# Routing and row scatter inside the second attention's loop, and experts that add their rows straight into the output

## The diff under test

`norm_and_route` and `combine` are gone. In `attention_1` each tile, once its output is added, is stored to `out`, normalised, turned, gated and routed within the loop, in steps put between the steps of the next tile, on all four engines; GpSimd scatters the tile's rows twice (once for each chosen expert). Each expert has a region of 4096 rows of its own, so that a row's place is known at once; a row carries its token number, its first expert and its weights in four further columns. `x_slots`, filled with zeros during the first attention, grows from 9984 x 256 to 34816 x 260. The first slot's weights are loaded and split within the last tile. `slot_tables`, a short stage, derives each slot's expert and start. `experts` decodes a row's weight and token on VectorE, adds the bias `b2`, scales the rows, and GpSimd adds them into `out` by two indirect DMAs per slot that accumulate. The eight subtractions of a slot stay on GpSimd.

```diff
 # attention_0
-    FILLS = 8
-    fill = NS * SLOT * C // P // FILLS
+    FILLS = 26
+    fill = SLOT_ROWS * ROW // P // FILLS
 # attention_1, GpSimd
+            def scatter(n):
+                pool.wait_ge(row_ready, n + 1)
+                pool.sem_inc(pool_passed, 1)
+                for a in range(2):
+                    pool.indirect_dma_start(out=x_slots, out_offset=bass.IndirectOffsetOnAxis(ap=pos[:, a:a + 1], axis=0),
+                                            in_=row[:, :], in_offset=None).then_inc(row_free, 16)
...
                     second_part(n, c)
+                if last is not None:
+                    scatter(last)
+                    pool.wait_ge(row_free, last * 32 + 32)
+                    pool.sem_inc(row_taken, 1)
 # attention_1, TensorE
+            def turn_norm(n):
+                pe.wait_ge(norm_ready, n + 1)
...
+                for k in range(KC):
+                    last = nc.tensor.transpose(PS_N[:, P * k:P * k + P], row[:, P * k:P * k + P], ident)
+                last.then_inc(norm_turned, 1)
+            def gate_logits(n):
+                pe.wait_ge(norm_copied, n + 1)
+                for k in range(KC):
+                    last = nc.tensor.matmul(PS_G, normT[:, k, :], wg_t[:, k, :], start=(k == 0), stop=(k == KC - 1))
+                last.then_inc(logits_ready, 1)
+            def places(n):
+                pe.wait_ge(hits_ready, n + 1)
+                nc.tensor.matmul(PS_C, before_me, hits, start=True, stop=False)
+                nc.tensor.matmul(PS_C, ones, hsum, start=False, stop=True).then_inc(prefix_ready, 1)
...
                 for c in range(LAG, CH):
                     values(n, c - LAG)
+                    if c == LAG and prev is not None and next_turns:
+                        gate_logits(prev)
...
                     if c == CH - 1 and next_turns:
+                        if prev is not None:
+                            pe.wait_ge(gate_step, prev * GATE_STEPS + 1)
                         count_fails(n + 1, 1 - b)
                     turn(n, b, c)
                 values(n, LAG)
+                if prev is not None and next_turns:
+                    pe.wait_ge(fails_step, n + 2)
+                    places(prev)
                 values(n, LAG + 1)
                 for c in range(CH):
                     if c >= CH - LAG and next_turns:
                         turn(n + 1, 1 - b, c - (CH - LAG))
+                    if c == CH - 1 and scores_too:
+                        turn_norm(n)
                     if scores_too:
                         scores(n + 2, c)
 # attention_1, VectorE
+            def normalise(n, b):
+                ch = Chain(dve, ln_step, n * LN_STEPS + 1)
+                dve.wait_ge(o_done, n + 3)
+                ch.link(nc.vector.bn_stats(stats, tok[b]))
+                ch.link(nc.vector.bn_aggr(mv, stats))
...
+                for _ in range(ROOT_STEPS):
+                    ch.link(nc.vector.scalar_tensor_tensor(out=root, in0=rstd, scalar=rstd, in1=var, op0=ALU.mult, op1=ALU.mult))
+                    ch.link(nc.vector.tensor_scalar(root, root, -0.5, 1.5, op0=ALU.mult, op1=ALU.add))
+                    ch.link(nc.vector.tensor_tensor(out=rstd, in0=rstd, in1=root, op=ALU.mult))
+                dve.wait_ge(row_taken, n + 1)
+                nc.vector.tensor_scalar(row[:, 0:C], tok[b], mv[:, 0:1], rstd, op0=ALU.subtract, op1=ALU.mult).then_inc(norm_ready, 1)
...
+            def route(n):
+                dve.wait_ge(logits_ready, n + 1)
+                ch.link(nc.vector.tensor_tensor(out=logit, in0=PS_G, in1=bg_t, op=ALU.add))
+                ch.link(nc.vector.max(best, logit))
+                ch.step(nc.vector.max_index(where, best, logit))
...
+                nc.vector.tensor_tensor(out=hits, in0=hit[0], in1=hit[1], op=ALU.add).then_inc(hits_ready, 1)
+            def place(n):
+                dve.wait_ge(prefix_ready, n + 1)
...
+                nc.vector.tensor_tensor(out=row[:, R_DIFF:R_DIFF + 1], in0=first, in1=row[:, R_SECOND:R_SECOND + 1],
+                                        op=ALU.subtract).then_inc(row_ready, 1)
...
-                    take_top(n + 2, b, between=lambda: add_output(n, b, r * 16 + 16))
+                    take_top(n + 2, b, {CH // 2: lambda: finish_tile(n, b, r * 16 + 16)})   # add_output, then normalise
+                    route(n)
                     weigh(n + 2, b)
+                    place(n)
 # experts, GpSimd
+            def second_parts(s, b, last=None):
                 for n in range(PIECES):
+                    raw, hi, lo = weight_part(e_parts[b], n)
                     pool.wait_ge(w_hi_ready, s * PIECES + (n + 1))
+                    nc.gpsimd.tensor_tensor(out=lo, in0=raw, in1=hi.bitcast(F32), op=ALU.subtract).then_inc(w_split, 1)
+                    if n == 3 and last is not None:
+                        add_rows(last, b)
+            def add_rows(s, b):
+                pool.wait_ge(o_scaled, s * SQ + SQ)
+                if not isinstance(s, int) or s > 0:
+                    pool.wait_ge(added, s * (16 * SQ))
+                pool.sem_inc(added_seen, 1)
+                for t in range(SQ):
+                    pool.indirect_dma_start(out=out, out_offset=bass.IndirectOffsetOnAxis(ap=token[b][:, t:t + 1], axis=0),
+                                            in_=yr[b][:, t, :], in_offset=None, compute_op=ALU.add).then_inc(added, 16)
 # experts, VectorE
+            def decode(s, at, b):      # four small operations on the rows' four columns, then:
...
+                dve.wait_ge(added_seen, s + 1)
+                nc.vector.tensor_copy(token[b], tokenf).then_inc(decoded, 1)
...
-                nc.vector.tensor_copy(yr[b], ps[:, PS_O:PS_O + 2, :].rearrange("p k c -> p (k c)")[:, 0:SQ * C]
-                                      ).then_inc(o_copied, 1)
+                nc.vector.tensor_tensor(out=yr[b], in0=ps[:, PS_O, :].rearrange("p (t c) -> p t c", c=C),
+                                        in1=b2_t[b].unsqueeze(1).to_broadcast([P, SQ, C]), op=ALU.add).then_inc(o_copied, 1)
+                dve.wait_ge(o_copied, s + 2)
+                for t in range(SQ):
+                    nc.vector.tensor_scalar(yr[b][:, t, :], yr[b][:, t, :], share[b][:, t:t + 1], None, op0=ALU.mult).then_inc(o_scaled, 1)
```

More of the change, by code:

```diff
@@ L95, in build @@
         eps = sb("eps", [P, 2])
-        weight = sb("weight", [P, TT, 2])
-        position = [sb(f"position{a}", [P, TT], U32) for a in range(2)]
+        row = sb("row", [P, ROW])
+        gate = sb("gate", [P, 136])
+        owner = sb("owner", [P, NS])
         slot_expert = sb("slot_expert", [P, NS], I32)
+        slot_base = sb("slot_base", [P, NS], I32)
         ps = ctx.enter_context(nc.psum_tensor("ps", [P, 8, 512], F32))
         group_norm_and_qkv(nc, ctx, ps, big, cst, eps, negt, x, wqkvT, t_col, t_row, consts, qk_scr)
-        attention_0(nc, ctx, ps, big, cst, negt, qk_scr, x_slots)
+        attention_0(nc, ctx, ps, big, cst, negt, qk_scr, x_slots, out)
@@ new lines, in build @@
+        attention_1(nc, ctx, ps, big, extra, cst, row, gate, q1_scr, tok_scr, q_parts, k_parts, v_parts, w_parts, wg, bg, x_slots, out,
+                    e_parts, weight_part, load_weights, w_loaded, w_hi_ready, w_split)
+        slot_tables(nc, ctx, ps, big, cst, gate, owner, slot_expert, slot_base)
+        experts(nc, ctx, ps, big, cst, owner, slot_expert, slot_base, b1, b2, x_slots, out, e_parts, h_parts, x_parts,
+                weight_part, load_weights, w_loaded, w_hi_ready, w_split)
@@ L898, in attention_1, with take @@
     PER = CH // PARTS
+    def take(n, dt=None, at=[0]):
+        a = gate[:, at[0]:at[0] + n]
+        at[0] += n
+        return a.bitcast(dt) if dt else a
+    normT = cst[:, C_GROUP:C_GROUP + KC * P].rearrange("p (k s) -> p k s", k=KC)
+    iota, before_me = cst[:, C_IOTA:C_IOTA + NE], cst[:, C_BEFORE:C_BEFORE + P]
+    hsum = take(NE)
+    wg_t, bg_t = take(KC * NE).rearrange("p (k e) -> p k e", k=KC), take(NE)
+    stats, mv, var, root, rstd = take(6), take(2), take(1), take(1), take(1)
+    logit, best, where = take(NE), take(NE), take(NE, U32)
+    wheref, hit, hits, picked = take(2), [take(NE) for _ in range(2)], take(NE), [take(NE) for _ in range(2)]
+    posf, pos = take(2), take(2, U32)
+    diff, ratio, both, first = take(1), take(1), take(1), take(1)
+    ROOT_STEPS = 3
+    LN_STEPS, GATE_STEPS, PLACE_STEPS = 6 + 3 * ROOT_STEPS, 6, 8
+    PS_N, PS_G, PS_C = (ps[:, PS_F, a:b] for a, b in ((P, 3 * P), (8, 8 + NE), (16, 16 + NE)))
     def sem(n):
         return ctx.enter_context(nc.semaphore("a1_" + n))
+    row_taken = sem("row_taken")
+    gate_loaded, row_free, ln_step, norm_ready = sem("gate_loaded"), sem("row_free"), sem("ln_step"), sem("norm_ready")
+    norm_turned, norm_copied, logits_ready, gate_step = sem("norm_turned"), sem("norm_copied"), sem("logits_ready"), sem("gate_step")
```

(143 more changed lines are left out.)

313 lines of the change are left out of this document (146 added, 167 removed).

## The program it belongs to

```python
x = x + conv_attention(group_norm(x))          # layer 0: 8 heads over 4096 positions
t = to_tokens(x)                               # 4096 tokens of 256 channels
t = t + _L1_attn_ref(_ln_t(t), ...)            # top 32 of 4096 scores, softmax over them, times v
t = t + _L1_ffn_ref(_ln_t(t), ...)

def _L1_ffn_ref(x, Wg, bg, W1, b1, W2, b2):
    gate_logits = xf @ Wg + bg                 # 8 experts
    top_w, top_i = jax.lax.top_k(gate_logits, 2)
    top_w = jax.nn.softmax(top_w, axis=-1)
    w_dense = sum(one_hot(top_i, E) * top_w[..., None], axis=1)
    for e in range(E):
        h = gelu(xf @ W1[e] + b1[e])           # 256 -> 1024
        out = out + w_dense[:, e:e + 1] * (h @ W2[e] + b2[e])
```

## Baseline

| what | value |
|---|---|
| time, median of 3 | 3178.62 us |
| the profiled execution | 3179.8 us, its span 3178.0 us |
| PE busy | 2838.4 us (89%) |
| DVE busy | 2216.3 us (70%) |
| ACT busy | 2008.6 us (63%) |
| POOL busy | 960.9 us (30%) |
| TensorE's granted clock, mean | 0.949 of full speed |

### Its profile

One profiled execution on the slowest core, in us unless ns is written; L12 is line 12 of the kernel. 1 busy time (PEld: TensorE's weight loads), 2 busy tenths in 40 slices (PEclk: granted clock), 3 DMA queues, 4 the chain that ended last, 5 costly groups with the idle time before them and its releaser, 6 DMA issues. The chain is left out here.

```text
span 3178.0 us, 55721 instructions
## 1 busy us (share of the span) xinstructions
PE 2838.4 (89%) x18084; PEld 1707.6 (54%) x18084; DVE 2216.3 (70%) x4322; ACT 2008.6 (63%) x2771; POOL 960.9 (30%) x834
## 2 busy tenths in 40 slices
PE   6889999999999999978799999999997629999980
PEld 2412222222222222234688888888887529999980
DVE  7758888788888888865766666666665317676763
ACT  1279998998899999940266666666664126665640
POOL 2200000000000000000144444444442368788866
PEclk9989999999999999999899999999997559999995
DMA  2250101010100100013000000000001236666644
GB/s 107 67 182 1 28 1 28 1 28 1 28 21 7 28 1 1 1 57 119 9 16 15 13 13 13 15 15 15 15 15 60 103 100 224 202 218 209 215 135 149
DMA packets 139684, 196.74 MB, mean 62 GB/s; under 512 B 15096, under 2 KB 120848, under 8 KB 136464
## 3 DMA queue, kind: packets, MB, share of 16 engines
q1 hardware_dynamic: 133136, 177.41, 17.6%
q0 software_dynamic: 6400, 17.44, 1.7%
HBM read 140.81 MB, written 54.00 MB: 61 GB/s over the span
## 5 line engine op out<-in xcount | busy, mean ns | idle before, releaser
L473 ACT ACTIVATE big<-ps,big 128x1024 f32<-128x1024 f32 x1024 | 1067.9, 1127 | 114.4 <-PE ps L571 114.4
L571 PE MATMUL ps<-big 128*128 128x512 f16 x2048 | 559.0, 384 | 16.7 <-DMA big<-qk_scr 12.9
L584 PE MATMUL ps<-big 128*32 128x512 f32 x4096 | 546.1, 605 | 20.2 <-ACT big L461 20.2
L528 DVE TENSOR_TENSOR big<-big 128x1024 f32<-128x1024 f32 x320 | 393.1, 1228 | 193.6 <-ACT big L473 172.8
L571 PEld LDWEIGHTS ps<-big 128*128 128x128 f16 x2048 | 146.9, 98 | 654.9 <-ACT big L473 427.0
L962 POOL TENSOR_TENSOR w_parts<-extra,w_parts 128x512 fp32r<-128x512 f32 x256 | 343.2, 1341 | 479.9 <-ACT w_parts L1086 479.8
L1469 POOL TENSOR_TENSOR e_parts<-big,e_parts 128x512 fp32r<-128x512 f32 x312 | 392.4, 1296 | 97.1 <-ACT e_parts L1541 97.1
L530 DVE TENSOR_TENSOR big<-big 128x1024 f32<-128x1024 f32 x320 | 397.0, 1241 | 11.0
L437 POOL COPY big<-big 128x512 f32 (+1 forms) x16 | 9.8, 613 | 1202.7 <-DVE big L511 1202.7
L1070 ACT ACTIVATE big<-ps 128x512 f32<-128x512 f32 x256 | 153.2, 598 | 340.5 <-PE ps L989 336.4
L1133 DVE MAX8 extra<-big 128x8 f32<-128x128 f32 x1024 | 217.0, 278 | 183.5 <-ACT big L1070 183.5
(11 more groups left out here) (179 smaller groups left out, 5455.7 us busy)
## 6 DMA issues: line engine op xcount, KB each, us to landing
big<-w_in SPq DMA_DIRECT2D x78, 1024.0 KB, 7.4
big<-qk_scr SPq DMA_DIRECT2D x64, 256.0 KB, 6.4
x_slots<-big SPq DMA_DIRECT2D x8, 1248.0 KB, 26.9
big<-x_slots SPq DMA_DIRECT2D x39, 256.0 KB, 7.6
y_slots<-big SPq DMA_DIRECT2D x39, 256.0 KB, 2.2
qk_scr<-big SPq DMA_DIRECT2D x64, 128.0 KB, 1.9
big<-x_in SPq DMA_DIRECT2D x8, 512.0 KB, 8.0
big<-xT_in SPq DMA_DIRECT2D x4, 1024.0 KB, 10.1
```

Source lines behind the costliest of these rows:

```text
L473: nc.scalar.activation(probs[:, g % RING_P, 2 * (u % 2):2 * (u % 2) + 2, :], ps[:, at:at + 2, :], ACT.Exp, bias=bound[hb]).then_inc(exp_do ...
L528: nc.vector.tensor_tensor(out=tmp[g % 2], in0=a, in1=b, op=ALU.add).then_inc(sum_done, 1)
L571: last = nc.tensor.matmul(ps[:, at + a, :], kst[hb][:, P * k:P * k + P], qst[hb][:, 2048 * half + 512 * (u // (2 * GROUPS)):][:, 0:512], s ...
L584: last = nc.tensor.matmul(ps[32 * j:32 * j + 32, PS_O, :], vh[hb][:, 4 * r + j, :], probs[:, g % RING_P, j, :], start=(r == 0), stop=(r == ...
```

## Expected

Both loops were taken as bound by TensorE. From 3178.6 us, 228 us of removed stretches went off and 85 us were added (62 in the attention, 23 in the experts), giving about 3035 us, range 2970 to 3100.

## Timing with the edit

Run time went up by 3.1%.

The kernel after takes 3277.55 us (median of 4 runs, 3277.47 to 3281.39) against 3178.56 us (median of 4 runs) for the kernel before: a ratio of 1.0313, with a 95% interval of 1.0295 to 1.0331, so 3.1% slower. The profiled execution took 3277.55 us, its span is 3275.7 us.

What follows compares the result with a forecast made beforehand.

Steps and rivals of the forecast that it cites:

- What was to be removed: Around the experts: two stretches with TensorE nearly idle, 145 us before their first product and 83 us after their last, 228 together.
- The larger fill of zeros: In the first attention: filling the larger slot buffer lies beside the matmuls and costs nothing.
- The step that failed in the experts: Experts: GpSimd's 2.3 us of waiting takes most of two issues' 1.9 us; 0.6 us on each of 39 slots, 23 us.
- The issue: Experts, on GpSimd: starting one indirect DMA takes 0.97 us, two per slot 1.9 us.
- The step that failed in the attention: Second attention: VectorE's waits take most of the normalising in; 2.0 us on each of 31 tiles, 62 us.
- A term that was put at nothing: Second attention: six small matmuls or transposes added per tile, with no TensorE time set on them.
- The gate's step before the count: Second attention: the gate's first step precedes a count already 0.47 us late, so TensorE waits; within 2.0 us a tile.
- The strongest way to the other side: Second attention: VectorE's idle 8.6 us a tile is forced, adding up to 240 us; about 3215 us in all; slower 0.05.

## Review

### Why the prediction was wrong

The forecast was 3035 us, within 2970 to 3100, and faster; the kernel takes 3277.55 us and is 3.1% slower.

- What was to be removed was sized well. Between the attention's end and the experts' first product 145 us were to go, and 138.7 went; behind the last product 83 us, and 79.7 went. The larger fill of zeros was said to cost nothing: the second attention's first exponentials start no later than before (1565.33 against 1566.59 us).
- The main cause of the outcome is that both loops grew by far more than was forecast, where most of the moved work was taken to fit into idle time: the second attention grew by 170.2 us (62 forecast) and the experts by 145.8 us (23 forecast), against 218 us saved. With the two indirect DMAs of each slot left out, and the normalised row made earlier and needed later in the attention, the kernel took 3044.78 us. That this is close to the forecast is no support for it, since the output then lacks the experts' share; it shows that these two causes make up 232.8 us.
- The step that failed in the experts: "GpSimd is busy for 10.1 us of a slot and waits 2.3; two issues take 1.9 of that", an issue being GpSimd's instruction that starts an indirect DMA. The 2.3 us were no slack. They are the way from a slot's first product over its Gelu and ScalarE's rounding of weights to the first subtraction for the next slot, whose first product waits for the eighth. With the 10.1 us of subtractions they made a ring of 12.3 us, as long as TensorE's own work: already before, the eighth subtraction ended 0.2 us ahead of the product (2863.97 and 2864.20 us). So the issues, put on GpSimd in the middle of it, lengthen the slot. TensorE's wait for GpSimd went from 0.2 us in 300 us to 2.9 us a slot, its granted clock from 1.00 to 0.92, and a slot took 16.1 us. With the issues left out the kernel took 3125.66 us, a slot 12.3 us.
- The issue was mis-sized as well: 0.97 us was read from the plain scatter, and the adding form takes 1.56 us. With plain writes in its place (0.98 us) the kernel took 3224.74 us, 52.8 us less.
- VectorE's first operation of the decoding stands for 5.4 us a slot in the kernel after, but is not the cause. With plain writes it still stood for 4.5 us, the slot was shorter by the two issues' saving, GpSimd's four subtractions beside it took 4.98 us against 5.06 for the four before, and TensorE waited for nothing but GpSimd. No run removed the stand alone; this is read from the trace.
- The step that failed in the attention: small operations at 0.16 us each and most of VectorE's waits taking the normalising in, so 2.0 us a tile. TensorE's wait for the normalised row was named, but within these 2.0 us; a tile grew by 5.4 us. Six of the nine operations of the inverse root read two tensors from SBUF and stood beside GpSimd's subtractions (0.57 and 0.51 us in the mean, one 1.27); the row came about 7 us after the tile's output was added, TensorE waited 2.7 us a tile (51.6 us in 19 tiles), and its granted clock fell, 0.61 in the mean of the 4 us after one such wait. The same computation with one-tensor operations took 3229.01 us; with the row also turned after the last scores 3197.87 us, at a clock of 1.00 and with 14.0 of the 51.6 us left. So 79.7 of the 170 us are shown to be the late row.
- A term that was put at nothing: the six small products were counted, but no TensorE time was set on them, in a loop that was taken as bound by TensorE. With both edits to the attention, at a clock of 1.00, TensorE was busy for 1.4 us a tile more than before, some 43 us in 31 tiles by this estimate.
- The gate's step before the count was named rightly and is small: the two waits there are some half a microsecond a tile each.
- What stays open: with both edits a tile is still 2.7 us longer than before. The trace shows 1.4 us more of busy TensorE, put down here to the added products, and 1.3 us more of waits; no run took these away.
- The strongest way to the other side was put at VectorE's idle time being forced, up to 240 us in the attention, and a slower kernel was given a chance of 0.05. The attention's 170 us lie between that and the forecast. Neither GpSimd's ring nor VectorE's operations standing beside GpSimd's was among the ways named.

### What to carry to other kernels

An engine's idle time is room only if what it waits for does not hang on what waits for it: follow the wait round, and where the ring is as long as the loop, any instruction put on that engine is paid in full. Before small VectorE operations are moved beside a busy GpSimd, look at how many tensors each reads from SBUF: here those with two lasted until GpSimd's running subtraction was through (1.27 us in place of 0.16), and one-column operations with per-partition scalars took 0.15 to 0.27 us. And set a price on every added product where TensorE is the bound. Size an issue from the same form of DMA, since the adding scatter cost GpSimd 1.56 us and the plain one 0.98.

### What the runs showed of the hardware that was not expected

- A VectorE operation with two tensors from SBUF can stand for more than one GpSimd instruction: 5.02 us in one slot, until four subtractions queued back to back were through. In the run without the row adds the same operations stood 1.12 and 1.33 us, about one subtraction each. Why GpSimd let VectorE in there and not here stays open.
- One-tensor operations of one column took 0.15 to 0.27 us while GpSimd subtracted, but a conversion of two columns stood 3.99 us, and the row's operation of 256 columns up to 1.44 us (0.41 at the least).
- An indirect DMA of 128 rows of 1 KB that adds in memory holds GpSimd for 1.56 us, one that writes for 0.98 us.
